# Layer-norm weight applied by GpSimd in FFN1, its shift by a 32-row matmul, quarter-row tiles, and halved ternary pieces in attention

**Profiler page.** The page is one execution under the profiler, slowest core; times in us unless marked ns, Lnnn a source line. Parts: engine busy times, 40 slices in busy tenths (PEclk is TensorE's granted clock), DMA queues, the critical chain, the costliest instruction groups (busy, mean ns, idle before and its releaser), DMA issues.

```text
span 4645.2 us, 69469 instructions; the slowest of 8 cores (4590.0 to 4645.2 us)
## 1 busy us (share of the span) xinstructions
PE 3855.9 (83%) x22532; PEld 1995.0 (43%) x22532; DVE 2696.9 (58%) x4020; ACT 2261.8 (49%) x3205; POOL 1205.8 (26%) x994
## 2 busy tenths in 40 slices
PE   1677799999983777777498898889988989979999
PEld 1333344444431333333255555555555555544444
DVE  3562455455473788888376667766666656651221
ACT  3763255555332677777355555545555555540100
POOL 0233000000011788888122222222222222220100
PEclk9898899999997888888799999999999999999999
DMA  9995977876465656565655555545655465439653
GB/s 236 308 309 187 304 259 253 258 261 243 155 232 153 200 175 203 186 188 177 209 171 182 173 171 174 185 169 165 187 173 172 140 170 159 134 95 270 166 152 100
DMA packets 228911, 906.06 MB, mean 195 GB/s; under 512 B 48688, under 2 KB 89920, under 8 KB 166736
## 3 DMA queue, kind: packets, MB, share of 16 engines
q1 hardware_dynamic: 185552, 729.58, 49.4%
q0 software_dynamic: 43008, 172.04, 12.4%
HBM read 745.74 MB, written 197.71 MB: 203 GB/s over the span
## 4 chain that ended last, share of the span: by engine, by line
PE 60%; DVE 11%; DMA 8%; issue 6%; DVEq 5%; POOL 3%; ACTq 3%; SPq 2%; ACT 1%; POOLq 0%; another core or an unknown queue 0%
PE pM L1395 16%; PE pF L652 16%; PE pO L1684 10%; PE pAV L1373 5%; PE pS L1336 4%; PE pTp L1354 4%; PE pQ L904 2%; DMA wch<-w 2%; DMA w1c<-w 2%; DVE nmx L1429 2%; POOL ga L1094 2%; PE pV L449 2%; PE pK L468 1%; ACTq L1034 1%; DVE gst L955 1%
## 5 line engine op out<-in xcount | busy, mean ns | idle before, releaser
L1395 PE MATMUL pM<-w2b,x2q 128*128 128x512 fp8e4 x4096 | 1083.8, 385 | 110.8 <-DVE mz L1507 94.5
L652 PE MATMUL pF<-w1b,xq1b 128*128 128x512 fp8e4 x4096 | 904.7, 384 | 82.4 <-DVE w1b L676 38.6
L1559 ACT ACTIVATE Pp<-pS,nmx 128x1024 bf16<-128x1024 f32 (+7 forms) x768 | 664.2, 866 | 596.1 <-DVE nmx L1429 514.2
L1429 DVE TENSOR_REDUCE nmx<-pS 128x1 f32<-128x1024 f32 (+4 forms) x640 | 636.3, 995 | 542.9 <-PE pS L1341 328.2
L904 PE MATMUL pQ<-xnr,wqb 128*128 128x512 bf16 x2048 | 517.9, 417 | 244.7 <-DVE rqb L983 165.5
L652 PEld LDWEIGHTS pF<-w1b,xq1b 128*128 128x128 bf16 x4096 | 403.7, 99 | 582.2 <-issue 112.3
L1395 PEld LDWEIGHTS pM<-w2b,x2q 128*128 128x128 bf16 x4096 | 375.9, 99 | 371.5 <-issue 136.4
L1684 PE MATMUL pO<-wob,at 128*128 128x512 bf16 x2048 | 444.5, 380 | 30.3 <-DMA at<-at_sc 30.3
L904 PEld LDWEIGHTS pQ<-xnr,wqb 128*128 128x128 bf16 x2048 | 212.7, 106 | 527.0 <-issue 337.4
L1579 ACT COPY PT<-pTp 128x1024 bf16<-128x1024 bf16 (+3 forms) x320 | 265.6, 830 | 306.2 <-PE pTp L1354 305.5
L1614 POOL TENSOR_TENSOR otm<-oev,rbc 128x512 f32<-128x512 f32 x128 | 168.1, 1313 | 927.1 <-DMA rbc<-r_sc 791.9
(11 more groups left out here) (147 smaller groups left out, 4850.3 us busy)
## 6 DMA issues: line engine op xcount, KB each, us to landing
wch<-w SPq DMA_DIRECT2D x192, 1024.0 KB, 8.5
x2q<-xq_sc SPq DMA_DIRECT2D x64, 2048.0 KB, 10.3
w1c<-w SPq DMA_DIRECT2D x64, 1024.0 KB, 11.8
h_sc<-abuf POOLq DMA_DIRECT2D x32, 2048.0 KB, 15.6
ga<-h_sc SPq DMA_DIRECT2D x64, 1024.0 KB, 5.9
rbc<-r_sc SPq DMA_DIRECT2D x128, 512.0 KB, 4.8
xq_sc<-x2st SPq DMA_DIRECT2D x16, 2048.0 KB, 7.3
xld<-x SPq DMA_DIRECT2D x16, 1024.0 KB, 10.8
```

The costliest lines, as they stand in the source:

```text
L652: ins = t.matmul(pF[u % 4][:, nb * 512:(nb + 1) * 512], xq1b[:, qt * D + dc * 128: qt * D + (dc + 1) * 128], w1b[bp % 2][:, dc * 1024 + nb ...
L1395: ins = t.matmul(pM[:], x2q[u % 2][:, oc * 128:(oc + 1) * 128], w2b[db % 2][:, oc * 512:(oc + 1) * 512], start=(oc == 0), stop=(oc == NOC ...
L1429: v.tensor_reduce(nmx[w % 4][:, o:o + 1], pS[n % 2][:, 0:cols], AX.X, ALU.max, negate=True).then_inc(S("f_mx"), 1)
L1559: ins = s.activation(Pp[n % 3][:, i * 512:i * 512 + cols], pS[n % 2][:, i * 512:i * 512 + cols], AF.Exp, bias=nmx[w % 4][:, o:o + 1], accu ...
```

**Old kernel.**

- time, median of 3: 4661.36 us (4658.41 to 4667.38)
- profiled execution, its own time: 4646.79 us
- its span (slowest core): 4645.2 us
- PE busy: 3855.9 us, 83%
- DVE busy: 2696.9 us, 58%
- ACT busy: 2261.8 us, 49%
- POOL busy: 1205.8 us, 26%
- L716, FFN1 eviction on DVE, PSUM and SBUF in, 128x1024: 1282 ns each
- L1094, multiplication by ln_g on POOL, 128x2048: 4524 ns each
- h_sc<-abuf, store of 2048 KB: 15.6 us from issue to landing

**Task.**

```python
xn = layernorm(x)
# attention: 32 query heads, 8 key/value heads, head_dim 128, RoPE, causal softmax
s = attn(xn, W_in, W_out)
# FFN with ternary weights and int8-valued activations
def bitlinear158(x, w, b):          # w -> {-1,0,1} * mean|w|
    return einsum(act_quant(rms_norm(x)), weight_quant(w)) + b
h = gelu(silu(bitlinear158(xn, w1, b1)))     # 2048 x 8192
h = (h - mean(h)) * rsqrt(var(h) + eps) * ln_g + ln_b
g = silu(bitlinear158(h, w2, b2))            # 2048 x 2048
return x + s * g
```

**Patch.** The layer norm is split by algebra: (h - m) r g + b = (h g) r + (-m r) g + b. POOL multiplies by g in H, in place, before h is stored; the remaining factor r is one scalar of each token, and the term (-m r) g + b is made by a matmul over nine filled rows of a 32-row operand, with g and b split into three bf16 parts and -m r likewise. Tiles of L hold 128 tokens and a quarter of the row, so the folding of four partitions by shuffles goes, and the statistics are one step in four instead of one in two. The new terms go to a PSUM tile pG of their own, and Q lags the h tiles by four steps. In F, the two DVE instructions of each ternary piece are placed apart from each other and from the FFN2 evictions, the eviction of attention output goes ahead of the next peak, and the first FFN2 matmuls of a unit go behind the attention matmuls of the same step.

```diff
 # H_vec: statistics by unit, 2 each at i == 1 and 2 of a batch of 4
-            if i == 3 and b >= 1:
-                stats(b - 1)
-            if i % 2 == 1 and m < 64:
+            if i in (1, 2) and b >= 1:
+                stats(4 * b - 6 + 2 * i)
+                stats(4 * b - 5 + 2 * i)
+            if i % 2 == 0 and m < 64:
 # H_pool
+        def weigh(u):
+            bp, b, i = u // NT, u // 4, u % 4
+            a = abuf[b % 2][:, i * 1024:(i + 1) * 1024]
+            if u % NT == 0:
+                g.wait_ge(S(f"h_g{bp % 2}"), 16 * (bp // 2 + 1))
+            g.wait_ge(S("h_bs"), u + 1)
+            g.tensor_mul(a, a, gbc[bp % 2][:]).then_inc(S("h_hg"), 1)
+        def h_store(u):
+            bp, qt = u // NT, u % NT
+            b, i = u // 4, u % 4
+            g.wait_ge(S("h_hg"), u + 1)
+            g.dma_start(out=h_sc[qt, :, bp * 1024:(bp + 1) * 1024],
+                        in_=abuf[b % 2][:, i * 1024:(i + 1) * 1024]
+                        ).then_inc(S(f"h_st{b % 2}_{i}"), 16)
...
 # L_pe
+        def terms(k, half):
+            qt, h = k // 4, k % 4
...
+            if 2 * k + half >= 1:
+                t.wait_ge(S("l_y"), 2 * k + half)
+            for nb in range(2):
+                o0 = half * 1024 + nb * 512
+                ins = t.matmul(pG[:, nb * 512:(nb + 1) * 512],
+                               m9[32 * h:32 * h + 32,
+                                  qt * 128:(qt + 1) * 128],
+                               g9[32 * h:32 * h + 32, o0:o0 + 512],
+                               start=True, stop=True)
+            ins.then_inc(S("l_tm"), 1)
 # each slot on PE: terms(sl, 0), 16 Q matmuls, terms(sl, 1), 16 Q matmuls, turn(sl - 5)
 # L_vec
-        def affine(k):
-            a = ga[k % 5]
-            v.wait_ge(S("l_mul"), k + 1)
-            v.tensor_tensor(a[:], a[:], gb2[1][:], ALU.add
-                            ).then_inc(S("l_y"), 1)
+        def shift(k, half):
+            qt = k // 4
+            a = ga[k % 8][:, half * 1024:(half + 1) * 1024]
+            if half == 0:
+                v.wait_ge(S(f"l_h{k % 8}"), 16 * (k // 8 + 1))
+            v.wait_ge(S("l_tm"), 2 * k + half + 1)
+            v.scalar_tensor_tensor(a, a, mv[:, 16 + qt:17 + qt], pG[:],
+                                   ALU.mult, ALU.add
+                                   ).then_inc(S("l_y"), 1)
...
+        for sl in range(NSLOT):
+            u = sl - LEAD - 1
+            if sl < NS:
+                shift(sl, 0)
+            if sl % 4 == 0 and 4 <= sl <= NS:
+                fold(sl // 4 - 1)
+            if 0 <= u < NQ:
+                rope(u, 0)
+                rope(u, 1)
+            if sl < NS:
+                shift(sl, 1)
+            if sl % 4 == 0 and 4 <= sl <= NS:
+                scales(sl // 4 - 1)
+            if sl < NS:
+                peak(sl)
 # L_act: norm goes; one copy for a turned tile
-        def norm(k):
...
-            s.activation(ga[k % 5][:], ga[k % 5][:], AF.Identity,
...
+            s.copy(x2p[k % 4][:].rearrange("p (j par t) -> p j par t", j=8,
+                                           par=2),
 # L_pool
-        def weigh(k):
-            g.wait_ge(S("l_zn"), k + 1)
-            g.tensor_mul(ga[k % 5][:], ga[k % 5][:], gb2[0][:]
-                         ).then_inc(S("l_mul"), 1)
 # F_pe
             mid = (m_at[n] + m_at[n + 1]) // 2
+            if m_at[n] % NOC == 0:
+                mid = m_at[n]
             fill(m_at[n], mid)
 # F_vec: out ahead of peak; tern in two halves
+            if n - 2 in pair_at:
+                out(pair_at[n - 2])
             if n + 2 < NP:
                 peak(n + 2)
...
-            if n - 2 in pair_at:
-                out(pair_at[n - 2])
             if n - 1 in unit_at:
                 rows(unit_at[n - 1])
-            for j in tern_of.get(n, ()):
-                tern(j)
+            for j in tern_of.get(2 * n, ()):
+                tern_a(j)
+            for j in tern_of.get(2 * n + 1, ()):
+                tern_b(j)
```

More of the change, by code:

```diff
@@ L134, in build_nc @@
     stc = sb(pa, "stc", [128, 2 * 12], F32)
+    gbt = sb(pa, "gbt", [128, 128], F32)
+    gbr = sb(pa, "gbr", [128, 128], F32)
+    gtm = [sb(pa, f"gtm{j}", [128, 128], BF16) for j in range(3)]
     pTx = [pst(pa, f"pTx{j}", [128, 1024], BF16) for j in range(2)]
@@ L147, in build_nc @@
     b1b = [sb(ph, f"b1b{j}", [128, 1024], F32) for j in range(2)]
+    gbc = [sb(ph, f"gbc{j}", [128, 1024], F32) for j in range(2)]
     abuf = [sb(ph, f"abuf{j}", [128, 4096], F32) for j in range(2)]
@@ L248, in A_sync @@
         s.dma_start(out=trif[:], in_=tri_h[:, :]).then_inc(S("tri_ld"), 16)
+        for j, row in enumerate((g2_h, bb2_h)):
+            s.dma_start(out=gbt[:, j * 64:(j + 1) * 64],
+                        in_=row[0].rearrange("(p f) -> p f", p=128)
+                        ).then_inc(S("a_gb"), 16)
         s.dma_start(out=cosk[:], in_=cos_h[:, :]).then_inc(S("a_cs"), 16)
@@ L258, in A_sync @@
                 xload(i + 3)
+            if i == 2:
+                s.wait_ge(S("a_gt"), 1)
+                for j in range(3):
+                    for r in range(2):
+                        s.dma_start(out=gsp_sc[j, r].rearrange(
+                                        "(p f) -> p f", p=128),
+                                    in_=gtm[j][:, r * 64:(r + 1) * 64]
+                                    ).then_inc(S("a_gs"), 16)
         while n < NW1:
@@ L314, in A_vec @@
         v.tensor_copy(trib[:], trif[:])
+        v.wait_ge(S("a_gb"), 32)
+        v.tensor_copy(gtm[0][:], gbt[:])
+        v.drain()
+        v.tensor_sub(gbr[:], gbt[:], gtm[0][:])
+        v.drain()
+        v.tensor_copy(gtm[1][:], gbr[:])
+        v.drain()
+        v.tensor_sub(gbr[:], gbr[:], gtm[1][:])
+        v.drain()
+        v.tensor_copy(gtm[2][:], gbr[:]).then_inc(S("a_gt"), 1)
         for i in range(NT):
@@ L625, in H_sync @@
             bp, qt = u // NT, u % NT
-            if qt == 0 and bp >= 2:
-                b1_row(bp)
+            if qt == 8 and 1 <= bp < NBP - 1:
+                b1_row(bp + 1)
+            if qt == 14 and 1 <= bp < NBP - 1:
+                g_row(bp + 1)
             if u % 2 == 0 and m < 64:
@@ L691, in tern2, with stats @@
                             ).then_inc(S("h_w2t"), 1)
[L693 to L702, removed]
+        def stats(u):
+            bp, qt = u // NT, u % NT
+            b, i = u // 4, u % 4
+            v.wait_ge(S("h_gl"), u + 1)
+            for nb in range(2):
+                k = (qt * 16 + bp * 2 + nb) * 6
+                ins = v.bn_stats(hst[:, k:k + 6],
+                                 abuf[b % 2][:, i * 1024 + nb * 512:
+                                             i * 1024 + (nb + 1) * 512])
+            ins.then_inc(S("h_bs"), 1)
         for m in range(8):
@@ L711, in H_vec @@
                 v.wait_ge(S(f"h_b{bp % 2}"), 16 * (bp // 2 + 1))
[L712 to L714 removed]
+            if b >= 2:
+                v.wait_ge(S(f"h_st{b % 2}_{i}"), 16 * (b // 2))
             v.wait_ge(S("h_mm"), u + 1)
@@ L739, in H_vec @@
                 c += 1
-        stats(NBAT - 1)
+        for u in range(NUH - 4, NUH):
+            stats(u)
         v.drain()
@@ L749, in H_vec @@
                             EPS).then_inc(S("h_var"), 1)
+        v.wait_ge(S("h_inv"), 1)
+        v.scalar_tensor_tensor(mres[:, 0:16], mv[:, 0:16], -1.0,
+                               mv[:, 16:32], ALU.mult, ALU.mult)
+        v.drain()
+        v.tensor_copy(mtm[:, 0:16], mres[:, 0:16])
+        v.drain()
+        v.tensor_sub(mres[:, 16:32], mres[:, 0:16], mtm[:, 0:16])
+        v.drain()
+        v.tensor_copy(mtm[:, 16:32], mres[:, 16:32])
+        v.drain()
+        v.tensor_sub(mres[:, 0:16], mres[:, 16:32], mtm[:, 16:32])
+        v.drain()
+        v.tensor_copy(mtm[:, 32:48], mres[:, 0:16])
         barrier(v, 2)
@@ L798, in H_pool @@
         for u in range(NUH):
-            if u % 4 == 1 and u >= 5:
-                h_store(u // 4 - 1)
+            if u >= 6:
+                weigh(u - 6)
+                h_store(u - 6)
             if u > W2T_U and c < 16:
@@ L803, in H_pool @@
                 c += 1
-        h_store(NBAT - 1)
+        for u in range(NUH - 6, NUH):
+            weigh(u)
+            h_store(u)
         while c < 16:
@@ L808, in H_pool @@
         for j in range(2):
-            g.wait_ge(S(f"h_st{j}"), 16 * (NBAT // 2))
+            for i in range(4):
+                g.wait_ge(S(f"h_st{j}_{i}"), 16 * (NBAT // 2))
             g.wait_ge(S(f"h_t{j}"), 16 * 8)
-        g.wait_ge(S("h_inv"), 1)
-        g.dma_start(out=mv_sc[:, :], in_=mv[:]).then_inc(S("h_mv"), 16)
-        g.wait_ge(S("h_mv"), 16)
         barrier(g, 2)
@@ L840, in q_store, with x_store @@
                                 ).then_inc(S(f"l_qd{u % 2}"), 16)
[L842 to L860, removed]
+        def x_store(k):
+            qt, h = k // 4, k % 4
+            s.wait_ge(S("l_te"), k + 1)
+            s.dma_start(out=xq2_sc[qt, :, h * 2048:(h + 1) * 2048],
```

(214 more changed lines are left out.)

203 lines of the change are left out of this document (72 added, 131 removed).

**Estimate beforehand.** It took DVE and its hand-overs with POOL to set the pace in the Q stage; 4661 - 140 (Q stage) + 10 (lead, tail) + 8 (FFN1) - 35 (attention) = 4504 us, predicted as 4500, range 4440 to 4570.

**After the run.** Change in run time: -6.3%.

The changed kernel takes 4378.94 us (median of 4, 4370.41 to 4535.69), the kernel before 4664.37 us beside it. The ratio is 0.9373, with a 95% interval of 0.9327 to 0.9420: faster by 6.3%, some 290 us, where 164 us were forecast. The profiled execution took 4371.36 us, its span is 4369.8 us.

The account below looks back on a forecast made before the run.

Parts of the forecast that it names:

- 35 us forecast: Attention with FFN2: PE waits 88 us for DVE's FFN2 eviction and 69 for the attention eviction; 35 us saved.
- The quarter: Attention with FFN2: the part of PE's waits for the two DVE evictions counted as saved, 35 us.
- forecast 8 us slower: FFN1: POOL's multiplication, about 2.3 us of a unit's 6.9, stays hidden behind PE; some 8 us show.
- only a tail to show: End of FFN1: only the last weighings and stores show, some 8 us.
- forecast 140 us less 10 for lead and tail: Q stage: 64 x 2.2 = 140 us saved, all on the path; 10 us back for lead and tail.
- what was said: Q stage, DVE: two fused operations on 1024 columns at 1.28 us each, the peak at 2.3 us.
- 8.9 us forecast: Q stage: a step falls from 11.1 to 8.9 us with hand-overs, PE and DVE nearly level.
- The lead and tail: Q stage's ends: four steps of lead hide partly behind the load of xnr, the tail grows; 10 us back.
- DVE and its hand-overs with POOL set the pace: Q stage before the change: DVE busy 177 of 200 us, POOL 164, PE 153; a step takes 11.1 us.
- The strongest way to slower: FFN1's 128 units lose 1.3 us each, Q steps fall only to 10.5; about 4790 us; slower 0.04.

**Why the prediction was wrong.**

The prediction was a gain of 164 us, to 4500 us, with 4440 to 4570 as the range; the kernel came to 4379 us. The sign was right. The main cause of the outcome is that PE waits less for DVE in three stages: its waits for DVE fell from 166 to 50 us in the Q stage, from 171 to 85 in attention with FFN2, and from 50 to 9 in FFN1, 243 us together. The stages gained 88, 139 and 55 us, and the places between them lost 7 us together.

**Attention: the largest error, 35 us forecast and 139 measured.** The step was to read PE's waits for the two DVE evictions, 88 and 69 us, and to count a quarter of their sum. Two things failed. The quarter had no row behind it: over the whole stretch these waits fell by half, from 171 to 85 us. And they are not all of it: PE's idle time in that stretch fell from 194 to 93 us (1884 - 1690.3 and 1745 - 1652.2), and PE's busy time fell by 38 us as the granted clock rose from 0.98 to 0.99. With all three edits of attention put back, the changed kernel's attention took 1881 us again, against 1745. With the ternary pieces whole again, at their old places and with their drains, the kernel lost 70 us; with the old order of peak, eviction and FFN2 matmuls it lost 66 us. The two are about equal, and their sum is close to the 143 us of both together, within the intervals. What the halving alone is worth, and which half of the order, stays open.

**FFN1: forecast 8 us slower, measured 55 us faster.** The step was that FFN1 is bound by PE and that the new multiplication stays hidden, with only a tail to show. The second half held: POOL takes 2.36 us of a unit's 6.9, and the buffers came back in time. The first half was a share read as a fact. PE was busy 904 of 954 us, and part of the rest belonged to the last ternary piece of each weight block, made on DVE behind eight statistics: seven waits at the ends of blocks, 30.4 us, of which one alone had 13.7, as DVE had also waited for a store of w2. The change moves these pieces one unit earlier, a line that the prediction left out. That move alone, made in the kernel before, took FFN1 from 954 to 900.5 us and the kernel from about 4659 to 4604 us. The late row of the bias b1 looked worse in the list of DVE's waits, 106.7 us, but PE's own waits for evictions behind it were 4.3 us in all; with that row asked for late again, the changed kernel kept its time (ratio 0.9372 and 0.9373).

**The Q stage: forecast 140 us less 10 for lead and tail, measured 88 us.** The new operations cost what was said (1276 ns for the fused shift, 2286 for the peak). The mis-sized term is the step: 8.9 us forecast, 9.7 measured. The forecast looked at engines and not at SyncE's order, in which the store of a Q tile stood behind a load that waits for the quantization; POOL waited 289 us in 400 for the store. With the store asked for one step sooner the step took 8.6 us and the kernel another 62 us less, so PE and DVE alone would have met the forecast. The lead and tail, for which 10 us were counted, cost nothing that shows: the stretch before the first Q matmul grew by 8.7 us and the one behind the last shrank by 8.0.

**The cause in the Q stage was named only in part.** The prediction said that DVE and its hand-overs with POOL set the pace, and then summed DVE's own durations. Leaving only POOL's multiplication out of the kernel before took 85 us off the Q stage, with the additions, the normalization and the shuffles all kept. (That takes out a hand-over as well as the work; the two were not separated.) That this is close to the 88 us of the change is in part chance, for in the changed kernel the late store held back another 72 us of this stage (619.7 to 547.9). The multiplication held up DVE's small operations: 1913 ns for one on two numbers per partition, 161 ns without it. The Trainium skill says in "SBUF — State Buffer", section "SBUF: two separate sides", that DVE and GpSimd share a port pair under an exclusive lock, which the one that comes first keeps for its whole instruction; of DVE's operations it names those in a 2-port mode and those with two SBUF inputs, the latter only against a GpSimd operation that reads SBUF. The trace agrees: a DVE operation on two numbers per partition began at 1796.87 us and took 4.47 us, beside a POOL multiplication from 1796.80 us that took 4.51. (That one has a single SBUF input, and the trace does not show its mode; the one of 1913 ns has two.) It went the other way too: POOL's second addition of RoPE took 3320 ns beside DVE's addition of ln_b, 3316 ns with the multiplication left out, and 1269 ns in the changed kernel, which has no such addition.

**The other side.** The strongest way to slower had POOL's work in FFN1 slow DVE and return the buffers late. DVE was slowed (its busy time in FFN1 went from 492 to 604 us), yet PE's waits for DVE in FFN1 were 9.4 us in all, 7.8 of them while the first weights are made: DVE was busy for only two thirds of the stage. No DVE eviction waited for a buffer.

**What to carry to other kernels.**

Even where PE is over 90% busy, ask what ends each of its short gaps and which instruction of the other engine stands just ahead of it in program order: moving the ternary pieces of w1 by one unit, with no work removed, gave 55 us. DVE's long waits for the bias row, up to 23.3 us each, were worth next to nothing: with 71.7 us of them put back the changed kernel kept its time, since four PSUM tiles covered them. Price a gap by the stretch and not by the wait alone, for PE's busy time can fall with it as the clock rises: by 38 us in attention and 13 in FFN1. When an engine becomes faster, look next at the DMA queue's program order: a store behind a load that waits for something else kept back 62 us of this change.

**What the runs showed of the hardware.**

- Gaps of 2.75 us in FFN1's stream of matmuls were followed by a fall of TensorE's granted clock in some cases and not in others. In the kernel before, behind the gaps that end at 730.76, 963.96 and 1080.18 us the granted clock over the next 11 to 12 us was 0.85 to 0.87: some eight weight loads came every 0.43 us, which is TensorE at 1.2 GHz, before the pace of 0.21 us, 2.4 GHz, came back. From 730.76 us on, 45 matmuls took 11.56 us, about 1.8 us more than at the undisturbed 6.9 us for 32. Behind those that end at 617.34 and 845.87 us it stayed at 1.00.
- In FFN1 the ternary operation on DVE (128x2048, int8 to fp8) took 1231 ns on average before, and 2158 ns, up to 3504, with POOL's multiplication of 2.36 us in the stage. The eviction with its first operand in PSUM and one in SBUF kept 1281 ns on average, with none of the 128 over 1285. RoPE with one operand in PSUM took 686 ns in the kernel before, where it also ran beside POOL's multiplication, and 689 after: those forms met no delay. The peak, one operand in SBUF, had 2286 ns in both kernels.
- The store of h by tiles of 512 KB landed in 4.5 us (median), where the 2048 KB one took 15.6: asked for by unit, it returns each buffer sooner.
